# Token stage of a fused embedding, mixer and expert kernel: 128-row real matrices replaced by 64-row planes on four quarters of the array

## The diff under test

build_tokens is written anew; the other blocks stay, and so does the form in which `h1` is stored. A head's real and imaginary part are two 64x64 planes. Two heads, one on partitions 0 to 63 and one on 64 to 127, make a stack; a group has NST = 2 stacks, a pass 16 heads, and there are four passes of 17 rounds. In `w` a stack has nine planes: 0 to 2 are the power as -im, re, im with its Krylov columns, 3 to 5 the transposed power as -im, re, im, 6 to 8 the inverse. A complex product is two accumulating matmuls of 64 rows, 64 columns and two moving planes: re times (re, im), then im times (-im, re). `power` writes a head's product to its own partitions (`diag`, bank 0 of the group's two), `transposed` writes the transposed product to the other half's partitions (`cross`, bank 1), so no turning is left but one (`turn`, round R_T). The Krylov series is built for even columns only, up to 64, and the odd ones are one more product (`odd`, R_U1).

In each power round (R_P1 to R_P7) ACT copies planes 1 and 2 of power and columns, DVE copies the two transposed planes across the halves in two instructions of 64 partitions, and POOL writes the negated planes 0 and 3 from SBUF (`neg`). In the squaring rounds ahead (up to R_F2) ACT writes plane 0 itself. POOL also adds the unit matrix for the inverse, scales the next pass's matrices within the current pass (`scale_early`), writes the constants after the first group of (0, R_P7), and multiplies `wout` in pass 3. PE waits ahead of each group's round for ACT, DVE and, but for R_T, POOL.

```diff
-R_SQ, R_F8, R_DA, R_POW, R_U0, R_U1, R_OUT = 0, 3, 4, 5, 12, 13, 14
+R_SQ, R_F1, R_F2, R_F3, R_DA, R_T = range(6)
+R_P1, R_P2, R_P6, R_P7 = 6, 7, 11, 12
+R_U1, R_U2, R_U3, R_OUT = 13, 14, 15, 16
...
+                def scale_early(it, r, g):
+
+                    if r == R_P2 + 2:
+                        pool.wait_ge(m_in[g], (it + 1) * 32)
+                        own.step(negated(nc.gpsimd, xm, it, g))
+                    elif r == R_P2 + 3:
+                        scaled(nc.gpsimd, xm, it, g).then_inc(m_ready[g], 1)
+                    elif r == R_P7:
+                        own.step(negated(nc.gpsimd, xt, it, g))
+                        scaled(nc.gpsimd, xt, it, g).then_inc(m_ready[g], 1)
+                    elif r == R_U2:
+                        pool.wait_ge(m_ready[g], 2 * it + 2)
+                        own.step(nc.gpsimd.tensor_copy(xf[:, ks(g), 0:3:2], xm[:, ks(g), 0:3:2]))
...
+                    if R_P1 <= r <= R_P7:
...
+                        pool.wait_ge(act_done[g], act_at(it, "c", r))
+                        neg(w[:, ks(g), 0, own_at], w[:, ks(g), 2, own_at]).then_inc(done, 1)
...
+                    if r <= R_F2 or R_P1 <= r < R_P6:
+                        pool.wait_ge(dve_done[g], dve_at(it, "q", r))
+                        neg(w[:, ks(g), 3, n64], w[:, ks(g), 5, n64]).then_inc(done, 1)
...
+                def power(it, r, g, st, im):
+
+                    k = g * NST + st
+                    n = TOK_N + (m_of(r) if r >= R_P1 else 0)
+                    out = diag(g, 96 if r >= R_P1 else TOK_N)
+                    for p in range(2):
+                        h = half(p)
...
+                            sta, mov = w[h, k, 4 + im, n64], w[h, k, pl(im), 0:n]
+                        last = mm(out[h, st, :, 0:n], sta, mov, start=im == 0, stop=im == 1)
+                    return last
...
+                        last = mm(cross(g)[half(1 - p), st], sta, mov, start=im == 0, stop=im == 1)
...
+                        pe.wait_ge(act_done[g], act_until(it, r - 1))
+                        pe.wait_ge(dve_done[g], dve_until(it, r - 1))
+                        if r != R_T:
+                            pe.wait_ge(pool_done[g], pool_until(it, r - 1))
...
+                    if r <= R_F2 or R_P1 <= r <= R_P6:
+                        for st in range(NST):
+                            for im in range(2):
+                                power(it, r, g, st, im)
+                                last = transposed(it, r, g, st, im)
...
+                        for to, src in ((n64, f64), (f64, n64)):
+                            v.tensor_copy(w[to, ks(g), 4:6, n64], cross(g)[src]).then_inc(done, 1)
...
+                        nc.scalar.copy(w[:, ks(g), 1:3, at:at + n], out[:, :, :, 0:n]).then_inc(done, 1)
+                        if r <= R_F2:
+                            nc.scalar.activation(w[:, ks(g), 0, at:at + n], out[:, :, 1, 0:n], ACT.Copy, scale=-1.0).then_inc(done, 1)
```

More of the change, by code:

```diff
@@ L85 @@
+ROUNDS = 17
 C_FILL = 3
 def tok_counts():
-    pe, dve, act = [], [], []
+    dve, act, pool = [], [], []
     for r in range(ROUNDS):
[L92 to L103, removed]
-            dve.append(("o", r))
[L105 to L112, removed]
@@ L113, in tok_counts @@
-    act.append(("c", 0))
-    return pe, dve, act
+        if r <= R_F2 or R_P1 <= r <= R_P7:
+            act.append(("c", r))
+            if r <= R_F2:
+                act.append(("n", r))
+            else:
+                pool.append(("w", r))
+        if r <= R_F3 or R_P1 <= r <= R_P6:
+            dve += [("p", r), ("q", r)]
+        if r in (R_F1, R_F2):
+            act.append(("f", r))
+            dve += [("f", r), ("g", r)]
+            pool.append(("g", r))
+        if r == R_F3:
+            act += [("f", r), ("g", r)]
@@ new lines, in tok_counts @@
+        if r == R_DA:
+            dve += [("c", r), ("i", r)]
+            pool += [("n", r), ("b", r)]
+        if r == R_T:
+            act.append(("c", r))
+            dve.append(("c", r))
+            pool += [("n", r), ("a", r)]
+        if r <= R_F2 or R_P1 <= r < R_P6:
+            pool.append(("n", r))
+        if r <= R_F3:
+            pool.append(("e", r))
+        if r == R_P1:
+            pool.append(("v", r))
+        if r == R_P7:
+            pool += [("u", r), ("v", r), ("z", r)]
@@ L187, in _ @@
[L187 to L198, removed]
@@ new lines, in inverse @@
+                def inverse(r, g, st, im, bank):
+                    k = g * NST + st
+                    for p in range(2):
+                        h = half(p)
+                        out = third(g)[half(1 - p), 1] if bank else (third(g)[h, 0] if r < R_F3 else diag(g)[h, st])
+                        mov = xf[h, k, pl(im)] if r == R_F1 else w[h, k, pl(im, 6), n64]
+                        last = mm(out, w[h, k, 5, n64] if im else pi[h, k], mov, start=im == 0, stop=im == 1)
+                    return last
@@ new lines, in turn, with odd @@
+                def turn(g):
+                    at = slice(first(R_T), first(R_T) + TOK_N)
+                    for st in range(NST):
+                        for k in range(2):
+                            for p in range(2):
+                                c = st * 128 + k * 64
+                                last = tr(ps[g][n64, p, c:c + 64], w[half(p), g * NST + st, 1 + k, at], ident[half(p), half(p)])
+                    return last
+                def odd(g, st, im):
+                    k = g * NST + st
+                    for p in range(2):
+                        h = half(p)
+                        last = mm(diag(g)[h, st], pa[h, k, im], w[h, k, pl(im), 0:EVEN], start=im == 0, stop=im == 1)
+                    return last
@@ new lines, in step @@
+                    if r in (R_DA, R_OUT):
+                        return
+                    act.wait_ge(pe_done[g], pe_at(it, r))
+                    if r <= R_F2 or R_P1 <= r <= R_P7:
+                        n = TOK_N + (m_of(r) if r >= R_P1 else 0)
+                        at = m_of(r) if r >= R_P2 else 0
+                        out = diag(g, 96 if r >= R_P1 else TOK_N)
+                        nc.scalar.copy(w[:, ks(g), 1:3, at:at + n], out[:, :, :, 0:n]).then_inc(done, 1)
+                        if r <= R_F2:
+                            nc.scalar.activation(w[:, ks(g), 0, at:at + n], out[:, :, 1, 0:n], ACT.Copy, scale=-1.0).then_inc(done, 1)
@@ new lines, in step @@
+                    if r in (R_F1, R_F2):
+                        nc.scalar.copy(w[:, k, 7:9, n64], third(g)[:, 0]).then_inc(done, 1)
+                    elif r == R_F3:
+                        nc.scalar.copy(w[:, ks(g), 7:9, n64], diag(g)).then_inc(done, 1)
+                        nc.scalar.activation(w[:, ks(g), 6, n64], diag(g)[:, :, 1], ACT.Copy, scale=-1.0).then_inc(done, 1)
+                    elif r == R_T:
+                        out = ps[g][n64, 0, 0:256].rearrange("p (s k c) -> p s k c", s=2, k=2)
+                        nc.scalar.copy(w[n64, ks(g), 4:6, n64], out).then_inc(done, 1)
+                    elif r == R_U1:
+                        nc.scalar.copy(w[:, ks(g), 1:3, 2 * EVEN:3 * EVEN], diag(g)).then_inc(done, 1)
+                    elif r in (R_U2, R_U3):
+                        u = (r - R_U1 + 1) * TOK_C
+                        nc.scalar.copy(uu[:, k, 1:3, u:u + TOK_C], chans(g)[:, 0]).then_inc(done, 1)
```

564 lines of the change are left out of this document (332 added, 232 removed).

## The computation

```python
def _bilinear(dt, Ac, Bc):
    half = (dt / 2)[:, None]
    A_back = I - half * Ac
    A_fwd = I + half * Ac
    dB = dt * solve(A_back, Bc)
    dA = solve(A_back, A_fwd)
def _krylov(L, dA, dB):            # L = 512
    x = dB[..., None]; A_ = dA
    while x.shape[-1] < L:
        x = concatenate([x, einsum('hnm,hml->hnl', A_, x)], -1)
        A_ = A_ @ A_
    return x
k = einsum('chn,hnl->chl', Cc, x).real      # all 64 heads, 16 channels
h = concatenate([k, text rows], 1)
h = h + mixer(layernorm(h)); h = h + experts(layernorm(h))
```

## The kernel as it stood

| | us |
|---|---|
| median of 3 runs | 1714.09 (1713.60 to 1718.17) |
| the profiled execution, own time | 1718.24 |
| its span, first to last instruction | 1716.5 |
| token stage, to the end of the last matmul | 383.0 |

### Profiler output for the unedited kernel

One profiled execution on the slowest core, in us unless ns is written; L12 is line 12 of the kernel. 1 busy time (PEld: TensorE's weight loads), 2 busy tenths in 40 slices (PEclk: granted clock), 3 DMA queues, 4 the chain that ended last, 5 costly groups with the idle time before them and its releaser, 6 DMA issues. The chain is left out here.

```text
span 1716.5 us, 31378 instructions
## 1 busy us (share of the span) xinstructions
PE 1550.0 (90%) x9263; PEld 1127.3 (66%) x9264; DVE 930.6 (54%) x2293; ACT 730.7 (43%) x1592; POOL 790.6 (46%) x678
## 2 busy tenths in 40 slices
PE   7999999996699999999999860499999999999997
PEld 6999999993675775766766430365565666565664
DVE  5555454531657889889888454143343434343443
ACT  2424343430757858758668110133333333333332
POOL 4230300001022438777877767445555555455554
PEclk9999999997789999999999575699999999999999
DMA  7220000003433553553542110577677777767665
GB/s 276 81 62 1 13 1 14 1 13 118 145 105 97 157 150 96 159 138 90 157 121 52 32 39 2 168 159 185 158 164 167 166 185 170 184 157 195 157 115 98
DMA packets 97702, 195.19 MB, mean 114 GB/s; under 512 B 38391, under 2 KB 46879, under 8 KB 92880
## 3 DMA queue, kind: packets, MB, share of 16 engines
q0 software_dynamic: 36992, 88.26, 24.0%
q1 hardware_dynamic: 60624, 105.78, 20.2%
HBM read 144.15 MB, written 49.84 MB: 113 GB/s over the span
## 5 line engine op out<-in xcount | busy, mean ns | idle before, releaser
L1945 PE MATMUL moe_ps_gu<-moe_wgu,moe_xt 128*128 x960 | 333.4, 491 | 0.0
L1803 POOL DMA_INDIRECT out_h<-moe_yy,moe_idx_s x121 | 190.8, 1577 | 257.6 <-DVE moe_idx_s L1865 117.7
L1029 POOL DMA_INDIRECT scratch_slots<-lay_toki,lay_slot x192 | 217.2, 1131 | 57.3 <-issue 57.3
L1945 PEld LDWEIGHTS moe_ps_gu<-moe_wgu,moe_xt 128*128 128x128 f32 x960 | 174.1, 191 | 97.2 <-issue 1.8
L1842 ACT ACTIVATE moe_sl<-moe_ps_gu 128x192 f32<-128x192 f32 x120 | 39.7, 331 | 367.2 <-PE moe_ps_gu L1945 367.2
L1305 PE MATMUL lay_ring<-head_wout,lay_yb 128*128 128x512 f32 x384 | 171.3, 600 | 3.4 <-POOL lay_yb L1001 3.3
L1446 DVE SCALAR_TENSOR_TENSOR lay_xa<-lay_ring,head_cw,lay_xa 128x378 f32<-128x378 f32 (+5 forms) x240 | 133.3, 606 | 66.7 <-ACT lay_xa L1092 64.8
L1221 PE MATMUL lay_ring<-lay_xnt,win_sb 128*128 128x128 f32 (+2 forms) x1152 | 159.8, 283 | 0.9 <-ACT lay_xnt L1124 0.7
L1797 POOL DMA_INDIRECT moe_xg<-scratch_xg,moe_idx_g x123 | 131.0, 1065 | 48.7 <-issue 28.0
L1221 PEld LDWEIGHTS lay_ring<-lay_xnt,win_sb 128*128 128x128 f32 (+2 forms) x1152 | 143.5, 192 | 5.0 <-issue 2.0
L247 POOL TENSOR_TENSOR tok_vv<-tok_w 128x512 f32<-128x512 f32 x16 | 16.6, 1038 | 263.6 <-ACT tok_w L449 227.1
(11 more groups left out here) (291 smaller groups left out, 2915.7 us busy)
## 6 DMA issues: line engine op xcount, KB each, us to landing
lay_m<-scratch_cum SPq DMA_DIRECT2D x16, 1536.0 KB, 8.8
moe_wgu<-in_wgu SPq DMA_DIRECT2D x32, 768.0 KB, 5.5
moe_wd<-in_wd SPq DMA_DIRECT2D x32, 384.0 KB, 7.4
out_h<-lay_hres SPq DMA_DIRECT2D x48, 128.0 KB
scratch_xg<-lay_x SPq DMA_DIRECT2D x48, 128.0 KB
win_sb<-in_win SPq DMA_DIRECT2D x1, 4384.0 KB, 16.8
tok_u_raw<-in_tok_u SPq DMA_DIRECT2D x16, 256.0 KB, 4.0
tok_v_raw<-in_tok_v SPq DMA_DIRECT2D x16, 256.0 KB, 4.0
```

Of the source, the lines that this page charges most:

```text
L1029: pool.indirect_dma_start(out=a["slots"], out_offset=bass.IndirectOffsetOnAxis(ap=slot[i % 2][:, j, k:k + 1], axis=0), in_=toki[i % 2][:, ...
L1803: pool.indirect_dma_start(out=a["out"], out_offset=bass.IndirectOffsetOnAxis(ap=idx_s[n][:, 0:1], axis=0), in_=yy[n][:], in_offset=None, b ...
L1945: last = mm(ps_gu[b][:], xt[b][:, t], wgu[:, bass.ds(r * KD + t, 1)].rearrange("p o n -> p (o n)"), start=t == 0, stop=t == KD - 1)
```

## Measured

New time over old: 0.9639, so faster.

The changed kernel took 1654.05 us (median of 4 runs, 1646.53 to 1661.05), the kernel before 1715.99 beside it (4 runs, 1713.60 to 1718.17): a ratio of 0.9639, 95% interval 0.9592 to 0.9685. It is faster by 62 us where 96 were forecast from the profile. The profiled execution took 1661.05 us with a span of 1659.3.

A forecast was written before the change was run, and what follows sets the result against it. PE's time was taken to bound the token stage. Terms 233 + 14 + 4 + 2 + 8 + 6 + 3 + 12 + 5 put its end at 287 us against 383.0, so about 1620 us; range 1590 to 1700 held 0.8.

The forecast's parts named there:

- POOL dearer: Power rounds: a negation costs 0.46 us or more, adding 20 us, 1640 in all; beyond that, in a 0.20 share with feeding.
- main branch: Token stage: four quarters side by side, 27 to 36 ns a record, 1590 to 1650 us; chance 0.62.
- PE, 233 + 14: Token stage on PE: 233 us for the columns on four quarters, plus 14 us for feeding at 30 ns a record.
- The feeding rival: PE's sequencer gives a record only every 43 ns: 1693 us; 0.20 shared with dearer POOL, 0.04 beyond 46 ns.
- Quarters taking turns: Row halves writing one bank don't run side by side, so each round but R_T doubles: 1821 us; chance 0.10.
- R_T to R_P1, 4 us: R_P1 waits for a copy, POOL's negation and a 256-column copy: about 1 us a pass, 4 us.
- R_P4, R_P5, 2 us: The next pass's scaling lifts POOL to 1.1 and 1.3 us against PE's 0.96: 2 us in all.
- R_P7, 8 us: POOL needs 2.3 us a group against PE's 1.31, delaying R_U1 and R_U2 some 2 us a pass: 8 us.
- constants, 6 us: 18 constants in POOL's queue between the first and second group of (0, R_P7): 6 us.
- wout, 3 us: Eight products of 1.2 us in pass 3; four of them in R_P1 meet 1.4 of slack: 3 us.
- Clock, 5 us: Short-record rounds R_U2 and R_U3 bring the granted clock down to 0.5: 5 us over the passes.
- the third rival: The clock stays at 0.5: 1820 us all through, about 1740 in half the rounds; chance 0.04.

The follow-up runs named there:

- e2: Changed kernel with POOL's negation written as a product with a tile of -1 instead of by a constant: 1633.62 us, ratio to before 0.9481.
- e3: Changed kernel with one more POOL negation in each power round, into a tile nobody reads: 1706.43 us in one run.
- e6: Changed kernel with the 18 constants and the wout products spread over POOL's slots in several rounds: 1652.02 us, ratio to before 0.9628.
- e1: Changed kernel with the negated plane 0 written by ACT instead of POOL in the power rounds too: 1622.63 us, ratio to before 0.9445.
- e8: e4 with the constants and wout products spread as in e6: 1618.16 us, ratio to before 0.9437.
- e5: The changed kernel run again unaltered, as the measure on the second chip: 1657.62 us, ratio to before 0.9662.
- e4: e1 and e2 together, against the changed kernel: ACT writes plane 0, POOL's remaining negations are products with a tile of -1: 1616.13 us, ratio to before 0.9389.

## Looking back

### Why the forecast was 34 us too low

The mechanism of PE was right: the columns, the quarters side by side, the rate of records. The step that failed is **the price of a negation on POOL**: "a negation costs between 0.29 and 0.46; I take 0.29". It measured 0.53, above even the upper bound, and 0.69 for 192 columns. The bound was drawn on the belief that a one-input step is cheaper than a two-input one. The 0.29 came from an affine selection, another operation, and the upper end from two-input rows; on this engine the one-input TENSOR_SCALAR is the dearer of the two forms (0.53 against 0.40 in e2). With 0.53, two negations and the hop make about 1.05 us, just over PE's 0.96 a slot, so each further step of POOL in a power round is paid nearly in full, as e3 and e6 show. The prediction had named this as a rival ("POOL dearer", 20 us more) and put 0.20 on 1650 to 1710; 1654 lies there and not in its main branch, and negations over 0.5 us were one of its own signs of being wrong.

With plane 0 taken off POOL, in e1, the stage ends at 288.0 where the forecast had 287. That closeness is in part luck: in e1 R_F1 to R_F3 still take 9 us more than counted (70.5 against 61.4, below), while R_U1 takes 17.4 where columns, queue and constants had 29.4.

Point by point, against the changed kernel's trace:

- **PE, 233 + 14.** The rate was right, the total in part by luck. With POOL out of the way (e8), R_P2 to R_P4 take 3.6 to 4.1 us for four groups in the first three passes, against 4 x 0.96; R_F1 takes 5.26 to 5.98 against 4 x 1.31, R_P7 5.0 against 5.24. The feeding rival (43 ns a record) fell: 32 records begin within 0.92 us, and the short ones every 21 ns. But the 14 came out by another road. Slots without a wait take 0.87 to 0.93 us in R_P2 to R_P4 and 1.31 in R_F1, the columns' own time, so the 30 ns a record is not what PE lost; it lost 10.0 us in the pauses shown above (7.9 in e5), which the forecast had at nothing. Their cause stays open: no run moves them, and their fixed places in PE's list speak against a wait for another engine.
- **Quarters taking turns.** Fell, though it held 0.10. Row halves write one bank in `diag` and four records pass in 0.11 us, if not in the 30 ns that were to be the sign. The Trainium skill, "TensorEngine Tiling (Array Packing)", section "Gotcha 1: PSUM Pressure", says that different row tiles cannot access one bank at the same time; this trace shows no such cost where they write different partitions of it, and the measurement decides here.
- **62 ns a matmul.** The Trainium skill, "TensorE: Matmul & The Clock Gate", section "Wait — 56ns, not 53.3ns?", gives some 62 ns per matmul where the sequencer's code decodes them. In this trace it is 21 ns a record, so the estimate of 468 us does not arise.
- **R_T to R_P1, 4 us.** Right: 3.9 us of waits in four passes.
- **R_P4, R_P5, 2 us.** Missed, by the price: with 1.04 for two negations the scaling adds 0.40 or 0.61 to a full queue. R_P5 and R_P6, where the late queue shows on PE, take 35.0 us in the first three passes, and at the last pass's 3.84 and 4.43, where nothing is scaled, would take 24.8: 10 us.
- **R_P7, 8 us, and constants, 6 us.** R_U1 takes 34.0 us in four passes against 14.4 at e4's 3.6: 19.6. The constants are 6.0 of it (R_U1 of the first pass in e5 against e6), as forecast; the R_P7 queue is the rest, 13.6 instead of 8, some of it at half clock (below), and in e1 it goes but for the first pass.
- **wout, 3 us.** Nearly right: R_P2 of the last pass takes 8.34 us against 4.1 to 4.3 in the two passes before it, 4 us.
- **Mis-sized: the inverse.** R_F1 and R_F2 were put at 1.31 us a group and R_F3 at 0.87; with the forecast's 30 ns a record, and 48, 48 and 32 records, the three are 61.4 us over four passes. They took 69.5, 8 us more. DVE has four copies in R_F1 and R_F2, 0.88 + 0.61 us and 1.55 from turn to turn, where the forecast counted two; POOL has a negation of `w`, one of the inverse and the addition `pi` (1.03 + 0.46). In R_F2 most slots are 1.31, some up to 2.1; the 1.55 shows in R_F3, which waits for R_F2's copies. Of the two engines DVE is the one that holds: in e2 POOL's part is shorter, and POOL then waits for DVE in each turn, which stays at 1.55 (100.96 - 99.41):

```profile
99.41 0.76 POOL L307 TENSOR_TENSOR tok_w<-tok_w,tok_mone 128x128 f32<-128x128 f32 x2 [0.38 <-DVE tok_w L603]
100.12 0.45 POOL L374 TENSOR_TENSOR tok_pi<-tok_w,tok_eye 128x128 f32<-128x128 f32 x1
100.96 0.76 POOL L307 TENSOR_TENSOR tok_w<-tok_w,tok_mone 128x128 f32<-128x128 f32 x2 [0.38 <-DVE tok_w L603]
```

  The three rounds still take 67.7 us in e2 and 67.4 in e8. About 3 of the 69.5 are pauses of PE. No run took one of DVE's copies away.
- **Not in the sum: R_P1 of the first pass.** It takes 6.9 us against 4.1 to 4.3 later. The pause of 3.17 us (42.05 to 45.22) stands in it, in the middle of the last group. DVE's two reductions of the table, 1.27 us, end at 42.09 and do not explain it: e5, the same kernel, has them too, pauses 0.4 us there, and its round takes 4.2.
- **The end.** 7.6 us from the last matmul to the next block instead of 4. The forecast named the doubled stores of `oo` and priced them at nothing. They end 5.5 us behind the last matmul, 1.2 before: 2.3 us of that are the longer list (6.10 against 3.83), 2.1 its later start behind shorter matmuls. Read from the rows; no run changes the stores.
- **Start, 12 us.** A little better than taken: first matmul at 5.8, first round done at 14.3.
- **Clock, 5 us.** The granted clock fell to 0.5, the 1.2 GHz level, six times in the stage, five times for 3.4 us and once for 6.8: after stalls of PE, the one behind the constants among them, and in the rounds of short records. Three stretches of the changed kernel, in the columns as above:

```profile
76.20:81.80 5.60, 0.03 (x1) 0.01 (x1) 0.44 (x2) 0.37 (x1) 4.53 (x20) 0.89 0.00 0
80.60:84.00 3.40, 1.97 (x32) 1.60 (x32) 0.14 (x1) 0.14 (x1) 3.32 (x11) 0.50 0.01 2
84.00:87.40 3.40, 3.02 (x58) 2.68 (x60) 0.75 (x4) 0.61 (x2) 3.24 (x9) 0.50 0.02 5
```

In the first stretch PE waits behind the constants; in the second, at half clock, it still waits for 1.4 us and so loses less than half. The 5 us are neither shown nor refuted: R_P2 of the first pass, with one such stretch in it, takes 5.2 us against 4.1 and 4.3 in the next two; R_U2 to R_OUT take 25.2 us against 20.8 counted, but the first pass takes 6.0 of it at full clock, more than the last one with a low stretch (5.5). The clock came back each time; that it stays low, the third rival, fell.

Round by round, against the forecast's own prices, the stage lost about 8 us in R_P5 and R_P6, 6 in R_P2 to R_P4, 5 in R_U1, 8 in the inverse and 6 in R_T and R_P1, where most of it is pauses, and won some 3 elsewhere: about 30, for 28.9 measured. The first three, two thirds of it, are mostly the price of the negation, with the pauses and the clock in them. The 28.9 and the 3.6 behind the stage put the forecast for a profiled execution, 1622, at 1654. The profiled execution took 1661.05, so the match with the median of 1654 is chance: the untouched blocks, from the table block's first matmul on, took 1329.5 us in the profile before, 1335.8 in this one and 1324.7 to 1340.1 in e1 to e8. That is why the ends of the stage say more here than the times do.

### What to carry to other kernels

Price an instruction on GpSimd from a row of the same operation and shape; where there is none, take the dearest row near it, not one with as few inputs, and leave room above it (here 0.46 would still have been short of 0.53). When work leaves a full engine, sum up the queue of every engine that inherits it round by round, the small steps too, and call a step free only if that sum stays clearly under the new slot. A list of constants is as cheap as the slack of the queue it stands in: spread over full slots it gained little, over slots with room nearly all of it.

### What the runs showed of the hardware that was not expected

- On POOL, a float32 multiplication of 128x128 by a constant takes 0.53 us and by a tile 0.40; of 128x192 0.69 and 0.505, so 2.5 against 1.6 ns a column. A copy of 256 columns takes 0.40.
- Float32 matmuls of 64 rows by 64 columns run on four quarters at once, 27 ns a record at 128 columns in each, with the two row halves writing one bank.
- In 7,552 such records PE paused 7.9 to 10.0 us in two executions without waiting for an engine, at places fixed in its list and 124 to 127 records from the next; the 2,880 larger records of the kernel before had no such pause. Why is open.
